# Attention and ternary feed forward on eight cores: M by column halves, projection inside the last score steps, feed forward chains split into slots

## The diff under test

- M = Wq^T Wk is formed by column halves (banks 0 to 7 hold 512 columns of all 1024 rows) instead of row halves. All of Wq and the first column half of Wk are loaded first, on two queues in turn, then four tiles of x, then the second half of Wk. Wq's and Wk's loading buffers change places.
- Tiles 0 to 7 of x take their 1/sqrt by ScalarE's Sqrt and VectorE's reciprocal; tiles 4 to 7 are normalised inside the first `q_proj`.
- `proj(t)` of a group of four tiles is called after every second group of the next `scores` (of `values` in the last step), its statistics and `newton` right behind it; the residual `ep_res(t - 2)` follows two tiles later, and x has a third buffer.
- `ffn_x` and `ffn_out` become separate functions with their own small buffers, called at fixed slots; `ffn_out_a(t - 2)` and `ffn_x_c(t + 2)` stand behind `ffn_q(t)`, `ffn_out_b` in the next tile's second slot. The output's scratch moves into the hidden tile. The last `ffn_2` goes by column halves.

```diff
+        def first_a(t):
+
+
+            ln_slot[t] = job_take()
+            s = ln_slot[t] % 4
+            lt, lb = ls[t % 4], f"ls{t % 4}"
+            stats(lt, lb, stage[s], f"ST{s}")
+            op("vector", lambda eng: eng.tensor_scalar_add(
+                out=col(lt, 16), in0=col(lt, 13), scalar1=EPS),
+                reads=[lb], writes=[lb])
+            op("scalar", lambda eng: eng.activation(
+                out=col(lt, 16), in_=col(lt, 16), func=AF.Sqrt),
+                reads=[lb], writes=[lb])
+
+        def first_r(t):
+            lt, lb = ls[t % 4], f"ls{t % 4}"
+            op("vector", lambda eng: eng.reciprocal(
+                out=col(lt, 14), in_=col(lt, 16)), reads=[lb], writes=[lb])
+            op("vector", lambda eng: eng.scalar_tensor_tensor(
+                out=col(lt, 15), in0=col(lt, 12), scalar=-1.0,
+                in1=col(lt, 14), op0=ALU.mult, op1=ALU.mult),
                 reads=[lb], writes=[lb])
 
...
+        qn = ("sync", "scalar")
+        for c in range(EC):
+            q_ = qn[c % 2]
+            op(q_, lambda eng, c=c: eng.dma_start(
+                out=wq_f[c][:], in_=wqt[c * P:(c + 1) * P, :]),
+                writes=[f"wq_f{c}"], dma=QUEUE[q_])
+            op(q_, lambda eng, c=c: eng.dma_start(
+                out=wk_f[c][:, 0:512], in_=wkt[c * P:(c + 1) * P, 0:512]),
+                writes=[f"wk_f{c}_0"], dma=QUEUE[q_])
         for j in range(4):
+            job_load(j, qn[j % 2])
         for c in range(EC):
+            q_ = qn[c % 2]
+            op(q_, lambda eng, c=c: eng.dma_start(
+                out=wk_f[c][:, 512:E], in_=wkt[c * P:(c + 1) * P, 512:E]),
+                writes=[f"wk_f{c}_1"], dma=QUEUE[q_])
+
+        def cast_wk(c, hf):
+            hs = slice(hf * 512, (hf + 1) * 512)
+            op("scalar", lambda eng, c=c, hs=hs: eng.copy(
+                out=wk_bf[:, c, hs], in_=wk_f[c][:, hs]),
+                reads=[f"wk_f{c}_{hf}"], writes=[f"wk_bf{c}_{hf}"])
+
+        def m_mm(b, hf, sc):
+            return mm(bank[b][:], wq_bf[:, sc, b * P:(b + 1) * P],
+                      wk_bf[:, sc, hf * 512:(hf + 1) * 512],
+                      sc == 0, sc == EC - 1)
+
+        def m_evac(b, hf):
+            hs = slice(hf * 512, (hf + 1) * 512)
+            if b % 2:
+                op("vector", lambda eng, b=b, hs=hs: eng.tensor_copy(
+                    out=m_sb[:, b, hs], in_=bank[b][:]), reads=[f"B{b}"],
+                    writes=[f"M{b}_{hf}"])
+            else:
+                op("scalar", lambda eng, b=b, hs=hs: eng.copy(
+                    out=m_sb[:, b, hs], in_=bank[b][:]), reads=[f"B{b}"],
+                    writes=[f"M{b}_{hf}"])
 
         for sc in range(EC):
             op("vector", lambda eng, sc=sc: eng.tensor_copy(
                 out=wq_bf[:, sc, :], in_=wq_f[sc][:]),
                 reads=[f"wq_f{sc}"], writes=[f"wq_bf{sc}"])
+            cast_wk(sc, 0)
+            group("tensor", [m_mm(b, 0, sc) for b in range(8)],
+                  reads=[f"wq_bf{sc}", f"wk_bf{sc}_0"],
+                  writes=[f"B{b}" for b in range(8)])
...
+        for b in range(8):
+            m_evac(b, 0)
+        first_a(0)
+        cast_wk(0, 1)
+        first_a(1)
+        cast_wk(1, 1)
+        first_r(0)
+        ln_b(0)
+        first_a(2)
+        cast_wk(2, 1)
+        first_r(1)
+        ln_b(1)
+        first_a(3)
+        cast_wk(3, 1)
+        first_r(2)
+        ln_b(2)
+        cast_wk(4, 1)
+        first_r(3)
+        ln_b(3)
+        for c in range(5, 8):
+            cast_wk(c, 1)
         for sc in range(EC):
+            group("tensor", [m_mm(b, 1, sc) for b in range(8)],
+                  reads=[f"wq_bf{sc}", f"wk_bf{sc}_1"],
+                  writes=[f"B{b}" for b in range(8)])
+        for b in (0, 1, 4, 5, 6, 7, 2, 3):
+            m_evac(b, 1)
...
+        def first_hook(ek):
+            t = 4 + ek // 2
+            if ek % 2 == 0:
+                first_a(t)
+            else:
+                first_r(t)
+                ln_b(t)
...
-
-        def ep_res(t):
-            lt, lb, xb = ls[t % 4], f"ls{t % 4}", f"x2_{t}"
-            sb = f"stt{t}"
-            stats(lt, lb, x2[t], xb)
+            lt, lb = ls[t % 4], f"ls{t % 4}"
+            stats(lt, lb, x2[t], f"x2_{t}")
             newton(lt, lb, col(lt, 13), col(lt, 14))
             op("gpsimd", lambda eng, lt=lt, t=t: eng.tensor_scalar(
                 out=stt[t][:, 0:1], in0=col(lt, 12), scalar1=col(lt, 14),
                 scalar2=-1.0, op0=ALU.mult, op1=ALU.mult),
-                reads=[lb], writes=[sb])
+                reads=[lb], writes=[f"stt{t}"])
+
+        def ep_res(t):
+
+            lt, lb, xb = ls[t % 4], f"ls{t % 4}", f"x2_{t}"
             op("vector", lambda eng, lt=lt, t=t: eng.scalar_tensor_tensor(
                 out=x2[t][:], in0=x2[t][:], scalar=col(lt, 14),
-                in1=x_own[t % 2][:], op0=ALU.mult, op1=ALU.add),
-                reads=[xb, lb, f"xo{t % 2}"], writes=[xb])
-            load_xo(t + 2)
-
-
-        def ffn_x(t):
-
-
-            lt, lb, xb = ls[t % 4], f"ls{t % 4}", f"x2_{t}"
+                in1=x_own[t % 3][:], op0=ALU.mult, op1=ALU.add),
+                reads=[xb, lb, f"xo{t % 3}"], writes=[xb])
+            load_xo(t + 3)
...
+        def ffn_x_a(t):
+
+            lt, lb, xb = ls[4 + t % 2], f"ls{4 + t % 2}", f"x2_{t}"
             st, sb = stt[t], f"stt{t}"
             stats(lt, lb, x2[t], xb)
-            newton(lt, lb, col(lt, 13), col(lt, 14))
             op("gpsimd", lambda eng: eng.tensor_scalar(
                 out=col(lt, 15), in0=col(lt, 12), scalar1=-1.0, scalar2=1.0,
-                op0=ALU.mult, op1=ALU.mult), reads=[lb], writes=[lb])
+                op0=ALU.mult, op1=ALU.mult), reads=[lb], writes=[f"nm{t}"])
             op("gpsimd", lambda eng: eng.tensor_scalar(
                 out=col(st, 0), in0=col(st, 0), scalar1=col(lt, 12),
                 scalar2=1.0, op0=ALU.add, op1=ALU.mult),
                 reads=[lb, sb], writes=[sb])
-            yield
+            newton(lt, lb, col(lt, 13), col(lt, 14))
+
+        def ffn_x_b(t):
+
+            lt, xb = ls[4 + t % 2], f"x2_{t}"
             op("scalar", lambda eng: eng.activation(
                 out=x2[t][:], in_=x2[t][:], func=AF.Identity,
-                bias=col(lt, 15)), reads=[xb, lb], writes=[xb])
-            yield
+                bias=col(lt, 15)), reads=[xb, f"nm{t}"], writes=[xb])
+
+        def ffn_x_c(t):
+
+            lt, lb, xb = ls[4 + t % 2], f"ls{4 + t % 2}", f"x2_{t}"
+            st, sb = stt[t], f"stt{t}"
             op("vector", lambda eng: eng.reduce_max(
                 out=col(st, 1), in_=x2[t][:], axis=AX,
                 apply_absolute_value=True), reads=[xb], writes=[sb])
@@ -829,25 +893,23 @@
                 out=col(st, 4), in0=col(st, 3), scalar1=col(lt, 14),
                 scalar2=QB, op0=ALU.mult, op1=ALU.mult),
                 reads=[sb, lb], writes=[sb])
+            op("gpsimd", lambda eng: eng.tensor_scalar(
+                out=scr[:], in0=x2[t][:], scalar1=col(st, 4), scalar2=MAGIC,
+                op0=ALU.mult, op1=ALU.add), reads=[xb, sb], writes=["scr"])
             op("vector", lambda eng: eng.tensor_scalar(
                 out=col(st, 5), in0=col(st, 2), scalar1=1.0 / QB,
                 scalar2=wsb[:, 0:1], op0=ALU.mult, op1=ALU.mult),
-                reads=[sb, "wsb"], writes=[sb])
-            op("gpsimd", lambda eng: eng.tensor_scalar(
-                out=scr[:], in0=x2[t][:], scalar1=col(st, 4), scalar2=MAGIC,
-                op0=ALU.mult, op1=ALU.add), reads=[xb, sb], writes=["scr"])
-            yield
+                reads=[sb, "wsb"], writes=[f"sx{t}"])
...
+        def ffn_1(t, slots):
...
-                next(fill, None)
+                for fn in slots.get(hg, ()):
+                    fn()
...
+            last = t == NT_OWN - 1
+            for (hfs, c) in ([((hf,), c) for hf in range(2)
+                              for c in range(4)] if last
+                             else [((0, 1), c) for c in range(4)]):
                 builds = []
...
+        def o_sc(t):
+
+
+            return h_sb[t % 2][:, 2048:3072], f"h{t % 2}_2"
+
+        def ffn_out_a(t):
             bs = [4 + 2 * (t % 2), 5 + 2 * (t % 2)]
-            lt, lb, xb = ls[t % 4], f"ls{t % 4}", f"x2_{t}"
+            lt, lb = ls[6 + t % 2], f"ls{6 + t % 2}"
             st, sb = stt[t], f"stt{t}"
+            so, ob = o_sc(t)
             for hf in range(2):
                 hs = slice(hf * 512, (hf + 1) * 512)
                 op("vector", lambda eng, hf=hf, hs=hs:
                    eng.scalar_tensor_tensor(
-                       out=scr[:, hs], in0=bank[bs[hf]][:],
+                       out=so[:, hs], in0=bank[bs[hf]][:],
                        scalar=col(st, 3), in1=b2_bc[:, hs],
                        op0=ALU.mult, op1=ALU.add),
-                   reads=[f"B{bs[hf]}", sb, "b2_bc"], writes=["scr"])
-            yield
-            stats(lt, lb, scr, "scr")
```

(175 more changed lines are left out.)

81 lines of the change are left out of this document (24 added, 57 removed).

## The computation

```python
q, k, v = LN(x) @ Wq.T + bq, LN(x) @ Wk.T + bk, LN(x) @ Wv.T + bv   # x: 16384 x 1024
z = softmax(q @ k.T / 32) @ v
x = x + LN(z)
# bitlinear(x, W, b): W ternary, round(W / mean|W|) in {-1, 0, 1} times mean|W|;
#   x rounded to 8 bits per token by its largest absolute value; then x @ W.T + b
h = gelu(bitlinear(LN(x), W1, b1))        # 1024 -> 4096
x = x + LN(bitlinear(h, W2, b2))          # 4096 -> 1024
```

## The kernel as it stood

| | |
|---|---|
| median of 2 runs | 2623.69 us (2622.49 to 2624.89) |
| profiled execution, its own time | 2622.49 us |
| span of its slowest core | 2620.9 us |
| TensorE matmul busy | 2408.8 us, 92% |
| VectorE busy | 1483.4 us, 57% |
| ScalarE busy | 733.6 us, 28% |
| GpSimd busy | 654.2 us, 25% |
| mean granted TensorE clock, all cores | 0.958 to 0.966 |

### Its profile

The page is one execution under the profiler, slowest core; times in us unless marked ns, Lnnn a source line. Parts: engine busy times, 40 slices in busy tenths (PEclk is TensorE's granted clock), DMA queues, the critical chain, the costliest instruction groups (busy, mean ns, idle before and its releaser), DMA issues.

```text
span 2620.9 us, 37199 instructions; the slowest of 8 cores (2615.0 to 2620.9 us)
## 1 busy us (share of the span) xinstructions
PE 2408.8 (92%) x10801; PEld 1078.7 (41%) x10978; DVE 1483.4 (57%) x2282; ACT 733.6 (28%) x930; POOL 654.2 (25%) x1896
## 2 busy tenths in 40 slices
PE   3999999999999999999999999999975488888886
PEld 1444444444444444444444444444432133333333
DVE  3244656556565456676666666654444566666664
ACT  3332222222232322323223232232100233333332
POOL 4120313123131222423324232231123211122221
PEclk8999999999999999999999999999987798889998
DMA  9141434344343224535444454324022322222222
GB/s 251 28 99 62 116 83 117 103 109 110 84 125 105 61 50 109 123 99 133 118 110 123 107 129 113 102 67 97 17 71 90 97 49 57 56 50 50 56 54 59
DMA packets 274808, 238.37 MB, mean 91 GB/s; under 512 B 227120, under 2 KB 231216, under 8 KB 274480
## 3 DMA queue, kind: packets, MB, share of 16 engines
q1 hardware_dynamic: 266928, 217.10, 33.4%
q0 software_dynamic: 5376, 10.49, 1.4%
q10 hardware_dynamic: 2304, 8.39, 1.0%
HBM read 166.73 MB, written 16.78 MB: 70 GB/s over the span
## 4 chain that ended last, share of the span: by engine, by line
PE 81%; DVE 6%; issue 5%; POOL 4%; ACT 2%; ACTq 1%; DMA 1%; POOLq 0%; DVEq 0%; SPq 0%
PE bank L304 81%; DVE sm L363 2%; POOL sm L354 1%; POOL sm L357 1%; DVE h_sb L863 1%; DVE sm L880 1%; ACT x L964 1%; DMA stage<-x_in 1%; DVE x L776 1%; DVE h_sb L905 0%; ACT hq L910 0%; ACTq L534 0%; ACT h_sb L868 0%; ACTq L531 0%; DVE sm L367 0%
## 5 line engine op out<-in xcount | busy, mean ns | idle before, releaser
L304 PE MATMUL bank<-p_sb,v_buf 128*128 128x512 bf16 x4013 | 895.6, 381 | 21.2 <-DVE q_fm L688 9.5
L304 PE MATMUL bank<-q_fm,k_buf 128*128 128x512 bf16 x4013 | 889.9, 379 | 8.1 <-ACT q_fm L623 3.7
L656 DVE TENSOR_TENSOR l_acc<-l_acc,p_sb 128x512 f32<-128x512 f32 x508 | 349.3, 688 | 474.9 <-ACT p_sb L646 464.4
L304 PEld LDWEIGHTS bank<-p_sb,v_buf 128*128 128x128 bf16 x4096 | 400.8, 98 | 504.9 <-issue 26.7
L304 PEld LDWEIGHTS bank<-q_fm,k_buf 128*128 128x128 bf16 x4096 | 400.1, 98 | 488.1 <-issue 5.6
L646 ACT ACTIVATE p_sb<-bank,sm 128x512 bf16<-128x512 f32 x512 | 339.8, 683 | 656.1 <-PE bank L304 420.2
L682 DVE TENSOR_TENSOR z_acc<-bank,z_acc 128x512 f32<-128x512 f32 x448 | 298.4, 685 | 150.7 <-PE bank L304 148.8
L344 POOL TENSOR_SCALAR sm<-sm 128x1 f32<-128x1 f32 x176 | 53.1, 302 | 1315.4 <-DVE sm L367 1313.0
L304 PE MATMUL bank<-w1q_sb,xq_fm 128*128 128x512 fp8e4 x1024 | 253.6, 411 | 103.7 <-DVE h_sb L863 84.2
L391 ACT ACTIVATE v_buf<-stage,sm 128x1024 bf16<-128x1024 f32 x128 | 158.6, 1240 | 627.0 <-POOL sm L381 622.6
L354 POOL TENSOR_SCALAR sm<-sm 128x1 f32<-128x1 f32 x528 | 207.7, 393 | 92.3 <-POOL sm L357 60.5
(11 more groups left out here) (70 smaller groups left out, 1089.6 us busy)
## 6 DMA issues: line engine op xcount, KB each, us to landing
stage<-x_in SPq DMA_DIRECT2D x128, 512.0 KB, 4.0
stage<-w1t SPq DMA_DIRECT2D x64, 512.0 KB, 4.3
stage<-w2t SPq DMA_DIRECT2D x64, 512.0 KB, 4.1
x_own<-x_in SPq DMA_DIRECT2D x16, 512.0 KB, 3.6
y_out<-x SPq DMA_DIRECT2D x16, 512.0 KB, 2.6
wq_f<-wqt ACTq DMA_DIRECT2D x8, 512.0 KB, 23.3
wk_f<-wkt ACTq DMA_DIRECT2D x8, 512.0 KB, 23.8
w1q_scr<-w_out POOLq DMA_DIRECT2D x32, 128.0 KB, 3.8
```

What stands on the lines that cost most here:

```text
L304: return lambda eng: eng.matmul(out, lhsT, rhs, start=start, stop=stop)
L656: eng.tensor_add(out=l_acc[:, qg, :], in0=l_acc[:, qg, :], in1=p_sb[pb][:, kt, :]),
```

## Expected

TensorE, never idle in the long middle, was taken to bound the kernel there, with waits to remove only at the two ends; 20 + 52 + 85 + 2 = 159 us off 2624 gave 2465 us, range 2437 to 2505.

## Measured

The kernel now needs 4.8% less time.

| | before | after |
|---|---|---|
| median of all runs | 2624.73 us (12 runs) | 2501.53 us (13 runs) |
| ratio, 95% interval | | 0.9515, 0.9489 to 0.9541 |
| profiled execution, its own time | 2622.49 us | 2501.51 us |
| spans of its cores | 2615.0 to 2620.9 us | 2472.9, 2474.5, and six at 2498.7 to 2500.0 us |
| TensorE matmul busy | 2408.8 us | 2400.8 us |

What follows compares the result with a forecast made beforehand.

Steps and rivals of the forecast that it cites:

- Start: scores 20 us earlier: Kernel start: with M by column halves, its second half overlaps its loads, so the first scores begin about 20 us earlier.
- Projection: 52 us: From the row-sum products to the first feed forward product: 139 us, 70 us of it work, 12 us staying; gain about 52 us.
- its two reasons: Projection stage: projections between score groups leave VectorE time, and residuals no longer wait for GpSimd's Newton steps; together about 52 us.
- 12 us at the turn: Turn to feed forward: about 12 us stay, as the first token tile needs statistics, Newton steps, rounding and transposition.
- Feed forward: 16 x 5.3 + 2 = 87 us: Feed forward: split chains cut a tile from 34.0 to 28.7 us, 85 us over 16 tiles; last output by halves 2 us.
- The last output by halves: 2 us saved: End of the kernel: handling the last output by halves was to save 2 us.
- The sum: 2465 us: Whole kernel: 20 + 52 + 85 + 2 = 159 us off 2624, so 2465 us.
- The way to the other side: VectorE waits as long in new slots, feed forward tiles take 36 us, projections stall scores: 2645 us; chance of slower 0.01.

## Looking back

### Why the prediction was right, and where it was not

**The main cause.** The kernel became faster mainly because VectorE, which takes its instructions in order, no longer stands for GpSimd's Newton chain in front of evictions that TensorE needs. With the feed forward output's chain alone put back in one run inside a tile, the kernel took 2532 us and a tile 33.89 us instead of 29.40, as before the change. With the old residual alone (statistics, Newton steps and residual in one piece) it took 2526 us, and TensorE waited 34.0 us for VectorE in the projection stage instead of 1.3. The start is a different gain: there the second half of M = Wq^T Wk is computed while weights still load, and with the loads and the order of the kernel before alone put back the time was 2495 us. The changed kernel, where no core loses clock, takes 2476 us. Feed forward, projection and start give about 74, 53 and 21 us, 148 in all; of the first, 58.5 us are the steady tiles.

The Trainium skill, "PSUM — Partial Sum Buffer", section "Engine vs sequencer instructions", says that VectorE's queue is strictly first in, first out. By that rule the trace with the output's chain put back agrees: after the 0.21 us aggregation and a 0.75 us eviction nothing of VectorE's ran for 5.37 us until the output's write could go.

**Start: scores 20 us earlier, because M's second half overlaps the loads. Right.** 97.35 us became 76.46 on a core that kept its clock. With the start of the kernel before put back, the first scores began at 96.92 us. TensorE's second half of M, before (core 2) and after (core 4):

```profile
61.66 15.55 PE L304 MATMUL bank<-wk_bf,wq_bf 128*128 128x512 bf16 x63 [3.19 <-DVE m_sb L557]
```
```profile
40.44 15.84 PE L304 MATMUL bank<-wk_bf,wq_bf 128*128 128x512 bf16 x63 [5.58 <-ACT wk_bf L573]
```

It begins 21.2 us earlier. Held back until the last piece of Wk had come, it cost 12 us (2488 against 2476 us).

**Projection: 52 us. Right in size, in part by luck, and with the weights of its two reasons the wrong way round.** The stretch from the first scores to the first feed forward product fell by 52.9 us. The prediction took 70 us of work and 12 us at the turn from a stretch of 139 us; that leaves 57 us, not 52. What was left idle was not 12 but 14.5 + 1.3 = 15.8 us, so the slip in the sum and the wait set too small nearly cancelled. Of the reasons, the projections between score groups came first and the late residual second. Put back in a row, the projections cost only 5.8 us; with the old residual alone the middle lengthened by 38.8 us, and with both by 54.7, of which 12.6 us are a wait for the softmax sums that the kernel before did not have. A row of four projections costs little when its VectorE work doesn't wait for GpSimd.

**Feed forward: 16 x 5.3 + 2 = 87 us. Too much; the mechanism was right, the term was mis-sized.** Measured were 73.5 us: 13 steady tiles of 33.90 - 29.40 = 4.5 us, 58.5 us in all ((2557.15 - 2116.43) / 13 between the third and the last `ffn_1` before, (2434.89 - 2052.64) / 13 after); 16.4 us at the entry, where the stretch from the first product to the third `ffn_1` fell from 76.9 to 60.6 us, and which no run took apart; and 1.4 us lost over the last tile and the tail. What the prediction had too small was the tile, 28.7 us against 29.4. TensorE alone needs 27.6 us, as the first two tiles show, and VectorE's busy time was not the limit: most tiles took 29.7 us because TensorE waited 1.95 us for an eviction behind the output's write, for which VectorE still stood 3.76 us. No run moved that write further back.

**The last output by halves: 2 us saved. The end got longer instead.** The time from the last product to the end grew from 15.7 to 22.1 us. What the halves alone do no run shows; what the trace shows is that three outputs stand behind each other at the end, each with VectorE waiting in order for the one before; the timeline of VectorE on core 0 of the changed kernel:

```profile
2472.29 1.28 DVE L1045 SCALAR_TENSOR_TENSOR x<-h_sb,sm,x 128x1024 f32<-128x1024 f32 x1 [6.44 <-ACT x L1042]
...
2483.12 1.28 DVE L1045 SCALAR_TENSOR_TENSOR x<-h_sb,sm,x 128x1024 f32<-128x1024 f32 x1 [6.12 <-ACT x L1042]
2484.32 0.74 DVE L1019 SCALAR_TENSOR_TENSOR h_sb<-bank,sm,b_bc 128x512 f32<-128x512 f32 x1
...
2494.31 1.28 DVE L1045 SCALAR_TENSOR_TENSOR x<-h_sb,sm,x 128x1024 f32<-128x1024 f32 x1 [6.12 <-ACT x L1042]
```

The last product ends at 2477.87 us, but its eviction begins at 2484.32, behind the output before it. The kernel before had evicted the last output but one from 2591.47 us on, during its last products, which ended at 2605.17 us.

**The sum: 2465 us, measured 2501.5.** Of the 36.5 us between them 11 are the feed forward and tail terms above, less what start and projection gave beyond their terms. The other 25.5 us are the clock: in the first series some cores were granted 0.81 from about 50 us to 208 us, which no term of the prediction held. The same kernel in a later series took 2475.5 and 2476.0 us, with every core at 2470 to 2474.5. That 2501.5 still lies in the stated range of 2437 to 2505 us is luck, since nothing in the range stood for a clock below 1.00; the 2476 us without that loss lie in it for the reasons given. The way to the other side, VectorE stalled in the new slots as long as before, did not come: it stood 3.76 us and not 5.34.

**What stays open.** Why the stretch came. It was there in six of seven comparable runs of the first series. Later the changed kernel itself was run again on one chip only, with two comparable runs, and variants with its start on three chips; none of them showed it. Whether the chip or the moment made the difference was not found. Extra dense work during the loads of the kernel before did not bring it (2625 to 2631 us, clock 1.00 from 100 to 208 us), but that ran on a chip where a variant with the new start did not show it either. Holding back M's second half gave 2488 us at full clock in two series, but in the one where the changed kernel ran beside it that kept its clock too, so this is no proof of a remedy. The kernel before had 1.00 of the clock from 100 to 208 us, and its cores ended at 2613 to 2626 us in its comparable runs, without two groups 26 us apart, so the new start may well be part of the cause; that was not shown.

### What to carry to other kernels

On an engine that works in order, put nothing that waits for a slow chain of another engine in front of work that TensorE needs: issue the chain's first half early and its last instruction as late as the buffers allow, and only then look at how the work is spread. Do the same for the very end, where a late write of one output blocks the eviction of the next. Compare the cores' granted clocks stretch by stretch before you judge a change by its time: here one and the same kernel is worth 123 or 149 us, and the two kinds of core differ in their granted clock.

### What the runs showed of the hardware

- In the first profile of the changed kernel six of the eight cores were granted 0.81 of TensorE's clock, between the two levels of 0.50 and 1.00 (1.2 and 2.4 GHz) that the kernel before had from 2302 to 2305 us and from 100 to 208 us; core 0 for 158 us from 50 us on, while core 4 had 0.99. Then they returned to 1.00 while the dense work went on for another 1700 us. Neighbouring cores (0 and 1, 2 and 3, 4 and 5, 6 and 7) went together in every run of that series. One block of 64 matmuls cost 16.96 instead of 13.97 us. The Trainium skill, "TensorE: Matmul & The Clock Gate", section "Seeing it yourself", tells of a peak-current limiter that, once three cores of a die run dense matmuls, takes the whole die to 13/16 of the clock and holds it while the dense load lasts. The level agrees, 13/16 is 0.81; the rest doesn't here: one pair of a die was spared, and the limit was lifted in the midst of the load.
- In a later series, on one chip, the changed kernel ended on all cores at 2470 to 2474.5 us in two comparable runs, and in the profiles of its variants the cores whose numbers stand here have 1.00 from 100 to 208 us.
- TensorE went on at half rate after a wait of the same length only sometimes: with the output's chain put back into the tile, eight products took 3.57 us after 4.02 us of idle time in one tile, and 1.89 us after the same 4.02 us in another.
